# The first experts' opening gate and up products issued in the attention's last pair

## The chip, the cores and the metric

The kernel runs on all 8 cores of one Trainium2 chip (two dies of four cores). Each core works on its own eighth of the batch, 16 sequences, and no core speaks with another. The metric is the device time in microseconds of the slowest core. Engines are named as in the profile: PE (TensorE matmuls), PEld (its weight loads), DVE (VectorE), ACT (ScalarE), POOL (GpSimd) and SP (SyncE, which issues DMAs).

## The reference, cut to what matters

A two-layer model on x of 128 sequences of 64 tokens, width 128. Each layer is a gated cross attention and a gated mixture of experts:

```
x = x + tanh(g_xattn[0]) * attention_0(layernorm(x), ctx, ctx)
x = x + tanh(g_ffn[0])   * experts_0(layernorm(x))
x = x + tanh(g_xattn[1]) * attention_1(layernorm(x), ctx, mask)
x = x + tanh(g_ffn[1])   * experts_1(layernorm(x))
```

The change touches the seam between the first two lines. experts_0 is:

```
logits  = flat @ gate_w.T ; scores = sigmoid(logits)      # 32 experts
groups of 4 experts are ranked, 4 of 8 groups kept, then the 8 best experts
combine = the 8 scores over their sum, 0 elsewhere
h_e     = silu(flat @ wg_e.T) * (flat @ wu_e.T)           # 64 wide per expert
out     = sum_e combine[:, e] * (h_e @ wd_e.T) + shared expert
```

All 32 experts are computed densely and weighted by combine.

## The kernel before, in words

A core has 1024 tokens: 8 tiles of 128, which the attention takes as 4 pairs (N = 4) and the experts as 2 groups of 512 tokens. The stages attention_0, experts_0, attention_1, experts_1 are blocks of hand-written instruction queues, one per engine. Each engine runs its queue in order; semaphores join them. At the end of a block all engines meet (the profile's line L378), so nothing of the next block starts before the last engine has finished. PSUM tensors belong to a block: attention_0's `scores` (four banks) is given up before experts_0 takes its own `gate` and `up` (two banks each).

**End of attention_0 (last pair, i = 3).** While the last pair's softmax is made, the first group's tokens (pairs 0 and 1) are already complete, so their layer norm and the experts' front end are woven in. PE turns z (`f0.turn_z`, L145) into bank 0 of `scores` (called `front`), ACT copies it to `zT_hi` and `zT` (L150, L151), DVE makes `zT_lo` (L155), PE makes the router's logits (L162) into the same bank, ACT takes their sigmoid (L225, `read_logits`). Then PE does the rest of the last pair: `turn(3,0)` (eight transposes of the probabilities, L733), `weigh_values(3,0)` (sixteen small products, L747), `turn(3,1)`, `output(3,0)` (L757), `weigh_values(3,1)`, `output(3,1)`. Between them stand copies on ACT, in this order: `keep_turned(3,0)` (two, L622, from bank `turned` to `probsT`), a dummy Silu that loads ACT's table (L684), `keep_heads(3,0)` (L635), `keep_turned(3,1)`, `keep_heads(3,1)`. Meanwhile DVE ranks groups and experts (L182 to L256) and ends with the combine weights in `f0.masked`.

**experts_0** runs 34 steps g: for each of two groups, 16 steps of two experts and one of the shared expert. A product is three matmuls of 512 columns (high times high, high times low, low times high; `product`, L849 to L851). Per step: PE makes gate (bank g % 2) and up (bank g % 2), spreads the combine weights over rows (`spread_weights`, L878), ACT makes `gated` by Silu (L965), DVE makes `raised` = up * gated (L1020) and `hidden` = spread * raised (L1002), ACT and POOL split hidden into a high and a low part (L955, L938), and four steps later PE adds the down product to `out_sum` (L868 to L870). With two banks each, the gate of step g waits for `gated` of g-2 and the up of step g waits for `raised` of g-2.

Before step 0 DVE splits the combine weights in two parts (`split_weights`, L207, L209), adds the attention's last output to x (L1008) and makes layer-norm statistics and variance of group 1 (L61 to L75). PE turns the weights (`f0.turn_weights`, L169) after step 0's products and ACT keeps them (`f0.keep_weights`, L175) after step 0's Silu. Behind steps 0 to 3 DVE also refines group 1's inverse root (L92 to L104) and normalizes it (`f0.normalize(dve, 1)`, L114); PE turns this z (`f0.turn_z(pe, 1)`, L145) behind the down product of step 5.

Of the kernel before, what the change touches and what calls it, by code (L numbers as in the profile page):

```python
# [16 lines left out]
F32 = mybir.dt.float32  # L17
# [7 lines left out]
P = 128  # L25
# [347 lines left out]
def attention_0(nc, s, a):  # L373
# [4 lines left out]
    with ExitStack() as ctx:  # L378
# [3 lines left out]
        def ps(name, shape, dt=F32):  # L382
            return ctx.enter_context(nc.psum_tensor("a0_" + name, shape, dt))
# [16 lines left out]
        mask_rows = sb("mask_rows", [NT, P], U8)  # L400
        pick = s.fa.z[:, :, :].rearrange("p t c -> p (t c)")[:, 0:E0 + E1]

        scores = ps("scores", [P, 2, 2, 4, 2, S])
        turned = ps("turned", [P, 2, 512])
        late = s.late
        early = ps("early", [P, 512])
# [12 lines left out]
        block = ctx.enter_context(nc.Block())  # L419

        f0 = s.f0
        front = scores[:, 0, 0, :, :, :].rearrange("p g b j -> p (g b j)")
        attn_staging = s.fa.q[:, :, :].rearrange("p (u c) t -> p u (c t)", u=2)
        q_rows = 2 * P
        first_on_sync = [(qk_in[:, :], a["qk_in"]), (s.ctxT[:, 0:q_rows], a["ctxT"][:, 0:q_rows])]
# [267 lines left out]
        def _(pe):  # L693
# [98 lines left out]
            f0.turn_z(pe, 0, front)  # L792
            pe.wait_ge(rest_loaded, 16 * len(rest))
            f0.logits(pe, 0, front)
            turn(N - 1, 0)
            weigh_values(N - 1, 0)
            turn(N - 1, 1)
            output(N - 1, 0)
            weigh_values(N - 1, 1)
            output(N - 1, 1)  # L800


def experts_0(nc, s, a):
# [5 lines left out]
    with ExitStack() as ctx:  # L809
# [3 lines left out]
        def ps(name, shape, dt=F32):  # L813
            return ctx.enter_context(nc.psum_tensor("e0_" + name, shape, dt))

        def sem(name):
            return ctx.enter_context(nc.semaphore("e0_" + name))
# [2 lines left out]
        hidden_hi, hidden_lo = sb("hidden_hi", [P, RING, 512], F32R), sb("hidden_lo", [P, RING, 512], F32R)  # L820
        yT = sb("yT", [P, 512])

        gate, up, spread = ps("gate", [P, 2, 512]), ps("up", [P, 2, 512]), ps("spread", [P, 2, 512])
        out_sum, turned = s.late, ps("turned", [P, 512])
        attended = s.late[:, 2 * P:4 * P]

        gate_mm, up_mm, spread_mm, down_mm = sem("gate_mm"), sem("up_mm"), sem("spread_mm"), sem("down_mm")
        gated_ready, raised_ready, hidden_ready = sem("gated_ready"), sem("raised_ready"), sem("hidden_ready")
        hidden_hi_ready, hidden_lo_ready, last_lo_ready = sem("hidden_hi_ready"), sem("hidden_lo_ready"), sem("last_lo_ready")
        yT_ready, y_mm, x_new, attended_added = sem("yT_ready"), sem("y_mm"), sem("x_new"), sem("attended_added")  # L830
# [7 lines left out]
        @block.tensor  # L838
        def _(pe):
            def turn_y():  # L840
                pe.wait_ge(yT_ready, 1)
                for t in range(4):
                    last = pe.transpose(turned[:, t * P:(t + 1) * P], yT[:, t * P:(t + 1) * P], s.ident[:, :])
                last.then_inc(y_mm, 1)

            def product(dst, n, col, m):
                w_hi, w_lo = s.w_hi[:, col:col + m], s.w_lo[:, col:col + m]
                hi, lo = s.zT_hi[:, n, :], s.zT_lo[:, n, :]
                pe.matmul(dst, w_hi, hi, start=True, stop=False)  # L849
                pe.matmul(dst, w_hi, lo, start=False, stop=False)  # L850
                return pe.matmul(dst, w_lo, hi, start=False, stop=True)  # L851

            def down_product(g):
                n, j = g // C0, g % C0
                m, col = rows(j), DOWN0 + j * D
                w_hi, w_lo = s.w_hi[0:m, col:col + D], s.w_lo[0:m, col:col + D]
                hi, lo = hidden_hi[0:m, g % RING, :], hidden_lo[0:m, g % RING, :]
                if g < STEPS - 2:
                    pe.wait_ge(hidden_lo_ready, g + 1)
                else:  # L860
                    pe.wait_ge(last_lo_ready, g - STEPS + 3)
                if g in (7, 12):
                    pe.wait_ge(chunk_ready, 1 if g == 7 else 2)
                if g == 0:
                    pe.wait_ge(attended_added, 1)
                elif j == 0:
                    pe.wait_ge(yT_ready, n)
                pe.matmul(out_sum[:, :], w_hi, hi, start=(j == 0), stop=False)  # L868
                pe.matmul(out_sum[:, :], w_hi, lo, start=False, stop=False)
                pe.matmul(out_sum[:, :], w_lo, hi, start=False, stop=(j == C0 - 1)).then_inc(down_mm, 1)  # L870

            def spread_weights(g):
                n, j = g // C0, g % C0
                if j == 0:
                    pe.wait_ge(f0.weights_ready, n + 1)
                if g > 1:
                    pe.wait_ge(hidden_ready, g - 1 if j >= 2 else g - 2)
                pe.matmul(spread[:, j % 2, :], s.pick0[:, 2 * j:2 * j + 2, :].rearrange("p e i -> p (e i)"),  # L878
                          s.weightsT[:, n, :], start=True, stop=True).then_inc(spread_mm, 1)

            def next_q(c):
                if c > 0:
                    pe.wait_ge(fa.q_ready, c)
                else:
                    pe.wait_ge(fa.zT_ready, 1)
                fa.make_q(pe, c, turned)

            for g in range(STEPS):
                n, j = g // C0, g % C0
                m = rows(j)  # L890
                if g > 1:
                    pe.wait_ge(gated_ready, g - 1)
                product(gate[0:m, g % 2, :], n, GATE0 + j * P, m).then_inc(gate_mm, 1)
                if g > 0 and (g - 1) % C0 < C0 - 1:
                    spread_weights(g - 1)
                if g > 1:
                    pe.wait_ge(raised_ready, g - 1)
                product(up[0:m, g % 2, :], n, UP0 + j * P, m).then_inc(up_mm, 1)
                if g == 0:
                    f0.turn_weights(pe, 0, turned)  # L900
                if n == 1 and 12 <= j < 16:
                    next_q(j - 12)
                if g >= LAG:
                    down_product(g - LAG)
                if n == 0 and j == 5:
                    f0.turn_z(pe, 1, turned)
                if n == 0 and j == 7:
                    f0.logits(pe, 1, turned)
                if n == 0 and j == 16:
                    f0.turn_weights(pe, 1, turned)  # L910
                if n == 1 and j == 5:
                    turn_y()
                if n == 1 and j == 11:
                    pe.wait_ge(x_new, 1)
                    fa.turn_z(pe, 0, turned)
            pe.wait_ge(fa.q_ready, 4)
            fa.turn_z(pe, 1, turned)
            for g in range(STEPS - LAG, STEPS):
                down_product(g)
# [25 lines left out]
        @block.scalar  # L945
        def _(act):
            def keep_y():
                act.wait_ge(down_mm, C0)
                act.activation(yT[:, :], out_sum[:, :], ACT.Copy, bias=0.0).then_inc(yT_ready, 1)

            def hidden_high(g):
                act.wait_ge(hidden_ready, g + 1)
                if g >= RING:
                    act.wait_ge(down_mm, g - RING + 1)
                act.activation(hidden_hi[:, g % RING, :], hidden[:, g % RING, :], ACT.Copy, bias=0.0).then_inc(hidden_hi_ready, 1)  # L955

            for g in range(STEPS):
                n, j = g // C0, g % C0
                m = rows(j)
                if n == 1 and j == LAG:  # L960
                    keep_y()
                act.wait_ge(gate_mm, g + 1)
                if g > 1:
                    act.wait_ge(raised_ready, g - 1)
                act.activation(gated[0:m, g % 2, :], gate[0:m, g % 2, :], ACT.Silu, bias=0.0).then_inc(gated_ready, 1)  # L965
                if g == 0:
                    f0.keep_weights(act, 0, turned[:, :])
                if g >= 2:
                    hidden_high(g - 2)
                if n == 1 and 12 <= j < 16:  # L970
                    fa.keep_q(act, 0, j - 12, turned[:, :])
                if n == 0 and j == 6:
                    f0.high_part(act, 1, turned[:, :])
                if n == 0 and j == 8:
                    f0.score(act, 1, turned[:, :])
                if n == 1 and j == 0:
                    f0.keep_weights(act, 1, turned[:, :])
                if n == 1 and j == 11:
                    fa.high_part(act, 0, turned[:, 0:2 * P])
            hidden_high(STEPS - 2)  # L980
            hidden_high(STEPS - 1)
            fa.high_part(act, 1, turned[:, 0:2 * P])

        @block.vector
        def _(dve):
# [27 lines left out]
            for g in range(STEPS):  # L1013
                n, j = g // C0, g % C0
                m = rows(j)
                dve.wait_ge(gated_ready, g + 1)
                dve.wait_ge(up_mm, g + 1)
                if g > 1:
                    dve.wait_ge(hidden_ready, g - 1)
                dve.tensor_tensor(raised[0:m, g % 2, :], up[0:m, g % 2, :], gated[0:m, g % 2, :], ALU.mult).then_inc(raised_ready, 1)  # L1020
# [679 lines left out]
def build(nc, a, out):  # L1700
    s = Shared()
    s.out = out
    with ExitStack() as ctx:
# [42 lines left out]
        s.ln = LayerNorm(nc, s, ctx)  # L1746
        s.f0, s.f1, s.fa = Front0(nc, s, ctx), Front1(nc, s, ctx), FrontA(nc, s, ctx)
        s.late = ctx.enter_context(nc.psum_tensor("late", [P, 512], F32))
        with nc.sbuf_tensor("pick0", [P, E0, I0], F32R) as s.pick0, nc.sbuf_tensor("kept_staging", [P, CHUNK0], F32) as s.kept_staging:
            attention_0(nc, s, a)  # L1750
            experts_0(nc, s, a)
        s.work = ctx.enter_context(nc.psum_tensor("work", [P, 3, 512], F32))
# [88 lines left out]
```

## Time and profile before

| what | value |
| --- | --- |
| median of 3 runs (lowest to highest) | 359.84 us (359.72 to 361.64) |
| the profiled execution's own time | 361.65 us |
| its span on the slowest core, core 5 | 359.9 us |
| spans of the 8 cores | 355.3 to 359.9 us |
| busy in the span: PE, PEld, DVE, ACT, POOL | 88%, 71%, 73%, 60%, 39% |
| attention_0 ends, experts_0's first matmul (core 5) | 78.25 us |

The span runs from the first to the last instruction of one core; the execution's own time is 1.8 us more. Busy shares are means over stages with different limits. The granted clock is the share of full speed that TensorE was allowed: 1.00 is 2.4 GHz and 0.50 is 1.2 GHz. A merged timeline row gives the start of the first instruction and the time to the end of the last. A matmul's duration is longer than the distance to the next one, since they are pipelined.

### The profile page before, as it was taken

To read this page: it belongs to the slowest core of one execution; us is meant where nothing else is said; L and a number is where in the kernel's file an instruction comes from. 1 tells how busy PE (TensorE), PEld (TensorE's weight loads), DVE (VectorE), ACT (ScalarE), POOL (GpSimd) and SP (SyncE) were. 2 spreads that over 40 slices of the span, in tenths; PEclk is the share of its full clock that TensorE was granted. 3 is DMA by queue.
4 is the path that set the end of the run, shared out by engine and by line. 5 is a ranking of instruction groups with operands and counts; after the bars stand their busy time and mean duration, and the time that the engine had idled before them with its cause. 6 is when DMAs were issued, how large, how long until landed. Compare 5 with 4: busy or idle time off the path is not lost. (4 is left out here: it accounts for less than half of the span.)

```text
span 359.9 us, 7122 instructions; the slowest of 8 cores (355.3 to 359.9 us)
## 1 busy us (share of the span) xinstructions
PE 317.3 (88%) x2682; PEld 254.2 (71%) x2682; DVE 264.3 (73%) x563; ACT 217.7 (60%) x372; POOL 140.2 (39%) x110
## 2 busy tenths in 40 slices
PE   0659879589999989899988999889699999999994
PEld 0447757567777758586877988768678787888883
DVE  2478668878768656855598939889459898777876
ACT  1676885555564644454485583746488778777770
POOL 3088777404655895342555675735000000000000
PEclk9998989789999999999999999999799999999998
DMA  4940422000000000000310322200025000700000
GB/s 128 273 113 4 131 76 73 2 1 2 0 0 3 1 1 2 0 1 0 118 60 9 113 59 64 59 4 2 2 46 190 2 0 5 204 30 29 2 1 29
DMA packets 7570, 16.51 MB, mean 46 GB/s; under 512 B 2016, under 2 KB 2656, under 8 KB 7536
## 3 DMA queue, kind: packets, MB, share of 16 engines
q1 hardware_dynamic: 5952, 11.80, 11.2%
q0 software_dynamic: 1152, 4.19, 3.9%
q8 instruction: 21, 0.34, 0.4%
q10 hardware_dynamic: 432, 0.07, 0.1%
q14 instruction: 13, 0.11, 0.1%
HBM read 15.50 MB, written 0.56 MB: 45 GB/s over the span
## 5 line engine op out<-in xcount | busy, mean ns | idle before, releaser
L938 POOL TENSOR_TENSOR e_hidden_lo<-e_hidden,e_hidden_hi 128x512 fp32r<-128x512 f32 x32 | 41.6, 1302 | 42.9 <-ACT e_hidden_hi L955 42.6
L1649 DVE TENSOR_TENSOR e_hidden_lo<-e_active,e_hidden_hi 128x512 fp32r<-128x512 f32 x64 | 43.6, 690 | 13.1 <-ACT e_hidden_hi L1609 11.4
L1618 ACT ACTIVATE e_active<-work,b_sb 128x512 f32<-128x512 f32 x48 | 32.8, 688 | 13.9 <-PE work L1764 13.8
L1020 DVE TENSOR_TENSOR e_raised<-e_up,e_gated 128x512 f32<-128x512 f32 (+1 forms) x34 | 23.4, 689 | 23.2 <-PE e_up L851 17.5
L965 ACT ACTIVATE e_gated<-e_gate 128x512 f32<-128x512 f32 (+1 forms) x34 | 20.2, 595 | 21.5 <-PE e_gate L851 21.3
L955 ACT ACTIVATE e_hidden_hi<-e_hidden 128x512 fp32r<-128x512 f32 x34 | 21.3, 629 | 19.3 <-DVE e_hidden L1002 19.1
L1609 ACT ACTIVATE e_hidden_hi<-e_active 128x512 fp32r<-128x512 f32 x48 | 29.9, 623 | 0.0
L723 PE MATMUL a_scores<-a_kz,a_qm 128*128 128x256 f32 x64 | 21.0, 487 | 3.2 <-ACT a_qm L615 3.2
L1308 ACT ACTIVATE a_probs<-a_probs 128x1024 f32<-128x1024 f32 x8 | 8.5, 1063 | 22.5 <-DVE a_probs L1194 22.5
L1002 DVE TENSOR_TENSOR e_hidden<-e_spread,e_raised 128x512 f32<-128x512 f32 x32 | 21.7, 680 | 0.0
L465 POOL TENSOR_TENSOR a_probs<-a_probs,a_rden 128x1024 f32<-128x1024 f32 x8 | 15.2, 1902 | 12.7 <-DVE a_rden L540 12.7
L1762 PE MATMUL work<-zT_hi,w_hi 128*128 128x512 f32 x48 | 19.5, 407 | 0.1
L723 PEld LDWEIGHTS a_scores<-a_kz,a_qm 128*128 128x128 f32 x64 | 15.0, 245 | 6.6 <-ACT a_qm L615 3.9
L1763 PE MATMUL work<-zT_lo,w_hi 128*128 128x512 f32 x48 | 19.0, 396 | 0.0
L1764 PE MATMUL work<-zT_hi,w_lo 128*128 128x512 f32 x48 | 19.0, 396 | 0.0
L1161 POOL TENSOR_TENSOR w_lo<-a_staging,w_hi 128x1024 fp32r<-128x1024 f32 x6 | 14.3, 2384 | 9.3 <-issue 9.3
L1142 POOL TENSOR_TENSOR a_probs<-a_probs,a_rden 128x512 f32<-128x512 f32 x14 | 14.2, 1037 | 5.0 <-DVE a_rden L1201 5.0
L868 PE MATMUL late<-e_hidden_hi,w_hi 128*128 128x512 f32 (+1 forms) x34 | 14.2, 416 | 1.3 <-POOL e_hidden_lo L938 1.1
L878 PE MATMUL e_spread<-weightsT,pick 128*128 128x512 f32 x32 | 13.3, 417 | 1.4 <-DVE e_hidden L1002 1.4
L849 PE MATMUL e_gate<-zT_hi,w_hi 128*128 128x512 f32 (+1 forms) x34 | 14.1, 414 | 0.3 <-PEq L378 0.3
L538 DVE TENSOR_REDUCE a_den<-a_probs 128x16 f32<-128x1024 f32 x8 | 9.7, 1213 | 6.0 <-ACT a_probs L629 6.0
L851 PE MATMUL e_gate<-zT_hi,w_lo 128*128 128x512 f32 (+1 forms) x34 | 13.5, 396 | 0.0
(273 smaller groups left out, 986.3 us busy)
## 6 DMA issues: line engine op xcount, KB each, us to landing
a_staging<-in_w_moe POOLq DMA_DIRECT2D x8, 512.0 KB, 4.1
e_spread<-f_rows SPq DMA_DIRECT2D x16, 256.0 KB, 6.1
fa_q<-in_w_attn SPq DMA_DIRECT2D x4, 512.0 KB, 7.1
kept_staging<-in_w_moe SPq DMA_DIRECT2D x3, 640.0 KB, 6.6
a_staging<-in_w_moe SPq DMA_DIRECT2D x2, 640.0 KB, 6.5
out<-x_sb SPq DMA_DIRECT2D x2, 256.0 KB, 2.0
x_sb<-in_x SPq DMA_DIRECT2D x1, 384.0 KB, 8.7
ctxT_sb<-in_ctxT SPq DMA_DIRECT2D x1, 384.0 KB, 7.5
```

The costliest lines, as they stand in the source:

```text
L723: last = pe.matmul(scores[:, t, half, :, b, :], q, kz[:, 2 * t + b, :, :], start=True, stop=True)
L938: pool.tensor_tensor(hidden_lo[:, g % RING, :], hidden[:, g % RING, :], hidden_hi[:, g % RING, :].bitcast(F32), ALU.subtract).then_inc(hid ...
L955: act.activation(hidden_hi[:, g % RING, :], hidden[:, g % RING, :], ACT.Copy, bias=0.0).then_inc(hidden_hi_ready, 1)
L965: act.activation(gated[0:m, g % 2, :], gate[0:m, g % 2, :], ACT.Silu, bias=0.0).then_inc(gated_ready, 1)
L1002: dve.tensor_tensor(hidden[:, g % RING, :], spread[:, j % 2, :], raised[:, g % 2, :], ALU.mult).then_inc(hidden_ready, 1)
L1020: dve.tensor_tensor(raised[0:m, g % 2, :], up[0:m, g % 2, :], gated[0:m, g % 2, :], ALU.mult).then_inc(raised_ready, 1)
L1609: act.activation(hidden_hi[:, g % RING, :], active[:, g % 4, :], ACT.Copy, bias=0.0).then_inc(hi_ready, 1)
L1618: act.activation(active[:, q % 4, :], up_bank(q), ACT.Gelu, bias=s.b1[:, q:q + 1]).then_inc(active_ready, 1)
L1649: dve.tensor_tensor(lo, active[:, g % 4, :], hi.bitcast(F32), ALU.subtract).then_inc(lo_ready, 1)
L1762: pe.matmul(up_bank(q), w_hi, z_hi, start=True, stop=False)
L1763: pe.matmul(up_bank(q), w_hi, z_lo, start=False, stop=False)
L1764: pe.matmul(up_bank(q), w_lo, z_hi, start=False, stop=True).then_inc(s.up_mm, 1)
```

## The change

The four PSUM banks become one tensor `banks` that lives through attention_0 and experts_0. In the attention it is the scores; in the experts its banks 0 and 1 are gate, 2 and 3 are up. `front` moves from bank 0 to bank 1. Two gate and two up products (steps 0 and 1) leave experts_0 and are issued in the attention's last pair: gate 0 and up 0 behind the logits, up 1 behind `turn(3,0)`, gate 1 behind `output(3,0)`. experts_0 starts with the turning of the combine weights on PE, and ACT keeps them ahead of the first Silu. DVE, POOL and SP get no other order.

```diff
 # attention_0
-        scores = ps("scores", [P, 2, 2, 4, 2, S])
+        scores = s.banks[:, :, :].rearrange("p (t h) (g b j) -> p t h g b j", t=2, g=4, b=2)
-        front = scores[:, 0, 0, :, :, :].rearrange("p g b j -> p (g b j)")
+        front = s.banks[:, 1, :]
 # its PE queue
             f0.logits(pe, 0, front)
+            pe.wait_ge(w_split, 2)
+            s.gate_product(pe, 0)
+            s.up_product(pe, 0)
             turn(N - 1, 0)
+            s.up_product(pe, 1)
             weigh_values(N - 1, 0)
             turn(N - 1, 1)
             output(N - 1, 0)
+            pe.wait_ge(f0.read_logits, 1)
+            s.gate_product(pe, 1)
             weigh_values(N - 1, 1)
             output(N - 1, 1)
 # experts_0
-        gate, up, spread = ps("gate", [P, 2, 512]), ps("up", [P, 2, 512]), ps("spread", [P, 2, 512])
+        gate, up, spread = s.banks[:, 0:2, :], s.banks[:, 2:4, :], ps("spread", [P, 2, 512])
 # its PE queue
+            f0.turn_weights(pe, 0, turned)
             for g in range(STEPS):
                 if g > 1:
                     pe.wait_ge(gated_ready, g - 1)
-                product(gate[0:m, g % 2, :], n, GATE0 + j * P, m).then_inc(gate_mm, 1)
+                    s.product(pe, gate[0:m, g % 2, :], n, GATE0 + j * P, m).then_inc(s.gate_mm, 1)
                 if g > 0 and (g - 1) % C0 < C0 - 1:
                     spread_weights(g - 1)
                 if g > 1:
                     pe.wait_ge(raised_ready, g - 1)
-                product(up[0:m, g % 2, :], n, UP0 + j * P, m).then_inc(up_mm, 1)
-                if g == 0:
-                    f0.turn_weights(pe, 0, turned)
+                    s.product(pe, up[0:m, g % 2, :], n, UP0 + j * P, m).then_inc(s.up_mm, 1)
 # its ACT queue
+            f0.keep_weights(act, 0, turned[:, :])
             for g in range(STEPS):
                 act.wait_ge(s.gate_mm, g + 1)
                 act.activation(gated[0:m, g % 2, :], gate[0:m, g % 2, :], ACT.Silu, bias=0.0).then_inc(gated_ready, 1)
-                if g == 0:
-                    f0.keep_weights(act, 0, turned[:, :])
 # build
+        def product(pe, dst, n, col, m):
+            w_hi, w_lo = s.w_hi[:, col:col + m], s.w_lo[:, col:col + m]
+            hi, lo = s.zT_hi[:, n, :], s.zT_lo[:, n, :]
+            pe.matmul(dst, w_hi, hi, start=True, stop=False)
+            pe.matmul(dst, w_hi, lo, start=False, stop=False)
+            return pe.matmul(dst, w_lo, hi, start=False, stop=True)
+        def gate_product(pe, j):
+            product(pe, s.banks[:, j, :], 0, GATE0 + j * P, P).then_inc(s.gate_mm, 1)
+        def up_product(pe, j):
+            product(pe, s.banks[:, 2 + j, :], 0, UP0 + j * P, P).then_inc(s.up_mm, 1)
```

## Rows read from the trace of the kernel before

**Rows 1.** Cores view: span and mean granted clock of the slowest core.
```profile
core 5: 359.9 us, clock 0.969
```

**Rows 2.** Timeline, PE: start, duration, line, operation, count, idle before; attention's end.
```profile
59.23 1.09 PE L733 MATMUL a_turned<-ident_sb,a_probs 128*128 128x128 f32 x8
...
68.24 1.89 PE L162 MATMUL a_scores<-f_router,zT 128*128 128x32 f32 x8 [1.99 <-DVE zT_lo L155]
69.94 1.95 PE L733 MATMUL a_turned<-ident_sb,a_probs 128*128 128x128 f32 x8
71.82 1.41 PE L747 MATMUL late<-a_probsT,a_vz 128*32 128x128 f32 x16
73.16 1.83 PE L733 MATMUL a_turned<-ident_sb,a_probs 128*128 128x128 f32 x8
74.92 0.97 PE L757 MATMUL late<-a_v_in,a_heads 128*64 128x64 f32 x16
75.82 0.64 PE L747 MATMUL late<-a_probsT,a_vz 128*32 128x128 f32 x16
76.97 0.97 PE L757 MATMUL late<-a_v_in,a_heads 128*64 128x64 f32 x16 [0.51 <-ACT a_heads L635]
```

**Rows 3.** Windows view, PE: stretch, its length, busy, granted clock, DMA share, GB/s.
```profile
27.00:30.00 3.00, 3.00 (x11) 0.50 0.02 5
...
68.00:74.00 6.00, 5.66 (x36) 0.50 0.00 0
74.00:75.00 1.00, 1.00 (x7) 0.64 0.00 0
...
256.00:262.00 6.00, 5.24 (x24) 0.50 0.00 0
```

**Rows 4.** Timeline, ACT, in the attention's last pair.
```profile
71.92 0.60 ACT L622 ACTIVATE a_probsT<-a_turned 128x512 f32<-128x512 f32 x1 [0.26 <-PE a_turned L733]
72.54 1.28 ACT L684 ACT_TABLE_LOAD   x1
...
74.31 1.32 ACT L622 ACTIVATE a_probsT<-a_turned 128x512 f32<-128x512 f32 x2
76.53 0.39 ACT L635 ACTIVATE a_heads<-late 128x256 f32<-128x256 f32 x1 [0.90 <-PE late L747]
```

**Rows 5.** Timeline, DVE, from the last ranking step to group 1's z.
```profile
76.98 0.29 DVE L256 TENSOR_TENSOR f_masked<-f_masked,f_total 128x128 f32<-128x128 f32 x1 [0.38 <-issue]
78.25 0.23 DVE L207 CAST f_parts<-f_masked 128x128 fp32r<-128x128 f32 x1 [0.98 <-PEq L378]
78.56 0.29 DVE L209 TENSOR_TENSOR f_parts<-f_masked,f_parts 128x128 fp32r<-128x128 f32 x1
...
81.13 0.69 DVE L1020 TENSOR_TENSOR e_raised<-e_up,e_gated 128x512 f32<-128x512 f32 x1 [0.16 <-issue]
...
88.22 2.10 DVE L114 TENSOR_SCALAR z<-x_sb,ln_mean,ln_rstd 128x128 f32<-128x128 f32 x4
```

**Rows 6.** Timeline, PE, at the start of experts_0 and at group 1's turn.
```profile
78.25 0.47 PE L849 MATMUL e_gate<-zT_hi,w_hi 128*128 128x512 f32 x1 [0.32 <-PEq L378]
...
79.72 0.60 PE L169 MATMUL e_turned<-ident_sb,f_parts 128*64 128x128 f32 x4
...
90.38 0.66 PE L145 MATMUL e_turned<-ident_sb,z 128*128 128x128 f32 x4 [0.33 <-DVE z L114]
```

**Rows 7.** Waits view, DVE from 78.5 to 90.3: who waited, for whom, us, times, longest.
```profile
DVE e_raised L1020 <- issue: 0.5, 3, 0.2
DVE e_raised L1020 <- PE e_up L851: 0.2, 1, 0.2
```

**Rows 8.** Windows view, all engines, 78.25 to 90.38: PE, PEld, DVE, ACT, POOL busy.
```profile
78.25:90.38 12.13, 11.79 (x52) 9.01 (x52) 10.43 (x35) 5.99 (x10) 3.98 (x3) 1.00 0.01 1
```

**Rows 9.** Timeline, PE, two neighbouring 256-column matmuls under the low clock.
```profile
259.03 0.41 PE L1426 MATMUL late<-a_o_lo,attn_hi 128*128 128x256 f32 x1
259.25 0.41 PE L1427 MATMUL late<-a_o_hi,attn_lo 128*128 128x256 f32 x1
```

More of the change, by code:

```diff
@@ L821, in experts_0 @@
         yT = sb("yT", [P, 512])
-        gate, up, spread = ps("gate", [P, 2, 512]), ps("up", [P, 2, 512]), ps("spread", [P, 2, 512])
+        gate, up, spread = s.banks[:, 0:2, :], s.banks[:, 2:4, :], ps("spread", [P, 2, 512])
         out_sum, turned = s.late, ps("turned", [P, 512])
         attended = s.late[:, 2 * P:4 * P]
-        gate_mm, up_mm, spread_mm, down_mm = sem("gate_mm"), sem("up_mm"), sem("spread_mm"), sem("down_mm")
+        spread_mm, down_mm = sem("spread_mm"), sem("down_mm")
         gated_ready, raised_ready, hidden_ready = sem("gated_ready"), sem("raised_ready"), sem("hidden_ready")
@@ L844, in turn_y @@
                 last.then_inc(y_mm, 1)
[L846 to L851, printed above, removed]
             def down_product(g):
@@ L961, in _ @@
                     keep_y()
-                act.wait_ge(gate_mm, g + 1)
+                act.wait_ge(s.gate_mm, g + 1)
                 if g > 1:
@@ L1016, in _ @@
                 dve.wait_ge(gated_ready, g + 1)
-                dve.wait_ge(up_mm, g + 1)
+                dve.wait_ge(s.up_mm, g + 1)
                 if g > 1:
@@ L1748, in build @@
         s.late = ctx.enter_context(nc.psum_tensor("late", [P, 512], F32))
-        with nc.sbuf_tensor("pick0", [P, E0, I0], F32R) as s.pick0, nc.sbuf_tensor("kept_staging", [P, CHUNK0], F32) as s.kept_staging:
+        def product(pe, dst, n, col, m):
[4 more added lines that the diff above has]
+            return pe.matmul(dst, w_lo, hi, start=False, stop=True)
+        s.gate_mm, s.up_mm = [ctx.enter_context(nc.semaphore("e0_" + name)) for name in ("gate_mm", "up_mm")]
+        def gate_product(pe, j):
+            product(pe, s.banks[:, j, :], 0, GATE0 + j * P, P).then_inc(s.gate_mm, 1)
+        def up_product(pe, j):
+            product(pe, s.banks[:, 2 + j, :], 0, UP0 + j * P, P).then_inc(s.up_mm, 1)
+        s.product, s.gate_product, s.up_product = product, gate_product, up_product
+        with nc.sbuf_tensor("pick0", [P, E0, I0], F32R) as s.pick0, nc.sbuf_tensor("kept_staging", [P, CHUNK0], F32) as s.kept_staging, nc.psum_tensor("banks", [P, 4, 512], F32) as s.banks:
             attention_0(nc, s, a)
```

## The prediction, made before the changed kernel was run

> **What bounds the kernel now.** I read the cores view first: core 5 sets the profiled time [rows 1], so all rows are core 5's. The change sits at the seam between attention_0 and experts_0, so the next views are the timelines of PE, ACT and DVE around 78.25 us, where the block ends. What to see there is who arrives last. DVE finishes its ranking at 77.27 and then stands 0.98 us until the block's meeting point [rows 5]; PE finishes at 77.94 and its first expert product starts at 78.25, 0.31 later [rows 2, 6]. So in the last pair PE's queue sets the end, and DVE has 0.67 us to spare. From the logits on PE has no gap over 0.1 us until 76.46, where it waits 0.51 for ACT's copy [rows 2]: work put into this queue isn't put into a hole.
>
> Then the windows view: the granted clock is 0.50, that is 1.2 GHz, from 68 to 74 and 0.64 on the mean of 74 to 75, which puts the return to 2.4 GHz at about 74.7 [rows 3]. Ahead of it PE had stood idle, the last 1.99 us before the logits [rows 2]. Eight transposes take 1.95 and 1.83 us here, and 1.09 under the full clock [rows 2].
>
> Last, who sets the pace after 78.25. Call the block's start T. PE looks full, 11.79 of 12.13 us up to 90.38 [rows 8], but it waits there 0.33 for z from DVE [rows 6], and DVE has waited 0.7 us in all since 78.5, of which 0.2 for PE [rows 7]. DVE's queue (split, attended add, variance, then raised, hidden and a refinement per step, then the normalizing that ends at 88.22 + 2.10 = 90.32) [rows 5] is one chain of work that begins at T. PE is full because it has just as much to do, not because the chain needs it to be.
>
> **The change part by part.** Six matmuls behind the logits (gate 0, up 0). Their banks are free and their weights split long before: POOL splits both pieces in its queue ahead of probabilities that PE has already turned. Zero wait, then; their cost is their length. A 256-column matmul follows its neighbour in 0.21 us under the low clock [rows 9]; 512 columns are twice that, 0.43 as an estimate. 6 x 0.43 = 2.56 us, so `turn(3,0)` starts at 69.94 + 2.56 = 72.50 instead of 69.94. Bounds: at the full clock the six products and their starts took 79.72 - 78.25 = 1.47 us [rows 6]; the clock row says that low is the nearer end [rows 3].
>
> From there, with the clock's return left at 74.7:
> - `turn(3,0)`: 1.95 [rows 2], ends 74.45; PE can issue again at 74.25.
> - up 1: one matmul low, two full, 0.43 + 2 x 0.25 = 0.93, to 75.2. It hides behind ACT's second copy of the turned probabilities, 74.5 to 75.1 (0.60 [rows 4]). Without that cover it would cost its 0.7 to 0.9.
> - `weigh_values(3,0)`: 0.64 at full clock where it was 1.41 [rows 2], to 75.85; the next transposes may start 0.25 before its end.
> - `turn(3,1)`: 1.09, 75.6 to 76.7.
> - ACT: from the table load's start to the end of `keep_heads(3,0)` it was 74.31 - 72.54 = 1.77 [rows 4]. The load was hidden behind slow transposes; now it starts at 75.1 and `keep_heads` ends at 76.85, so it is the late one, by 0.15.
> - `output(3,0)`: 76.9, PE free at 77.7 (0.97 less the overlap [rows 2]). ACT's next two copies take 1.32 [rows 4], to 78.15.
> - gate 1: 3 x 0.25 = 0.75, to 78.5. Part of it hides behind those copies; 0.35 sticks out. The wait that it brings is void: ACT's queue has the sigmoid ahead of copies that are done by then.
> - `weigh_values(3,1)` 0.64, copy 0.39 with its hops 0.46 [rows 4], `output(3,1)` 0.97 [rows 2]: 79.15, 79.6, 80.6.
>
> PE ends at 80.6 where it was 77.94: **+2.7 us** until T. It is less than the 4.0 of all twelve matmuls because `weigh_values(3,0)` and `turn(3,1)` move behind the clock's return, worth 0.8 each. DVE, whose split sits in the next block, now stands 3.6 us instead of 0.98.
>
> In experts_0 twelve matmuls go, some 12 x 0.25 = 2.9 us of PE's time. What is late next? Weights: split (0.6), turned (0.6), kept (0.6) [rows 5, 6, 4], so kept at about T + 1.95, where ACT then makes Silu 0 to T + 2.55. DVE comes to `raised(0)` at 81.13 = T + 2.88 in any case [rows 5], since its own adds and variance precede it. So ACT's new order costs nothing (0.33 of cover; without it, what exceeds that) and the ready products gain nothing at `raised(0)`. At `raised(1)` the wait for up 1 goes, under 0.2 us [rows 7]; I take 0.1. After that every `raised` finds its product: up 2 can end at T + 4.4 and DVE wants it at T + 6. z is ready at T + 12.07 as before, and PE, now early, waits there about a microsecond and in smaller pieces ahead of it. **PE's 2.9 us become waits.** Nothing behind z moves: PE stands at the same place as before, at the same distance from T.
>
> No row prices how the clock falls afterwards. The low stretch at 256 to 262 is over 6 us long where that around 27 to 30 is about half as long [rows 3]; with all work behind T shifted, it may be shorter or another longer. Three microseconds at 0.50 instead of 1.00 cost at most half of themselves: bounds -1.5 and +1.5. I take 0, as no row says which.
>
> Sum: +2.7 - 0.1 = **+2.6 us**. Against the profiled execution, 359.9 of span and 1.8 around it, this is 361.65 + 2.6 = 364.25. That execution is the highest of three, 1.8 above the median, for low stretches elsewhere or for other causes outside the edit; on the median it is 359.84 + 2.6 = 362.4.
>
> **The rivals.** *The clock returns early.* The low stretch of 68 to 74.7 is twice as long as that of 27 to 30 [rows 3]; were it cut in half, at 71.3, only logits and the first products run low. Then the same list gives: gate 0 and up 0 to 72.05 (three at 0.43, three at 0.25, 71.2 being about the turn), `turn(3,0)` 1.09 to 73.15, ACT's second copy to 73.75, table load and `keep_heads` 1.77 to 75.5, `output(3,0)` from 75.55 with PE free at 76.35, ACT's two copies to 76.85, gate 1 to 77.1, then 0.64, 0.46 and 0.97 to 79.2. That is +1.3 until T and +1.2 in all, 361.0: not slower by what can be measured. It decides if PE's work between 68 and 71.3 suffices. For it: full-width products replace transposes there. Against: logits and transposes filled that half without a gap [rows 2] and the clock stayed down. The Trainium skill ("TensorE: Matmul & The Clock Gate", Part 4) says that PE's transposes are not counted as busy work as matmuls are. By that rule this rival would come true, 361.0; the trace speaks against it in part, since the clock came back at 74.7 after a stretch that was half transposes [rows 2, 3].
>
> *The experts give the time back.* If z isn't what PE waits for, the 2.9 us return whole: 2.7 - 2.9 = -0.2, 359.6, no change. The place is L145 at T + 12.1; it decides from the point at which DVE's chain is shorter than PE's work. For it: PE's wait there is only 0.33, and z's normalizing took 2.10, longer than four short instructions need. Against: DVE waited 0.7 in 12 us [rows 7], so even with a short normalizing no more than some 1.7 can come.
>
> *PE's new idle time lowers the clock again.* In the first 3 us of experts_0 PE has about half its time to do. A low stretch there is mostly covered by DVE's pace; one that meets the first down products costs up to 3 us x 0.5 = 1.5: 363.9.
>
> **How the numbers follow.** Forecast 0.65, clock early 0.17, given back 0.08, clock lower again 0.10. The range leaves out most of the given-back case and takes in the early clock and, of the bounds -1.5 and +1.5, what reaches 1.3 above the forecast: 360.7 to 363.7. Half a per cent, about what a measurement of this kernel can tell from no change, is 1.8 us: slower begins at 361.64. The forecast (0.57 of its 0.65) and the last rival give 0.67 slower; the early clock, the given-back case and the forecast's low end 0.30 same; 0.03 faster.
>
> **What would show it.** In the changed profile: the six products behind the logits 0.43 apart and the clock at 0.50 until some 6.5 us after the logits' start (early clock: until 3); the table load ending last ahead of `keep_heads(3,0)`; the first expert instruction 2.7 later than 78.25; DVE's wait at the meeting point 3.6; z at T + 12.07 and PE waiting for it about 1 us instead of 0.33; total PE idle in the first 12 us near 3. The forecast is wrong if PE's distance from T to L145 shrinks, or if the low stretch has another length.

## The result, and the profile after

The changed kernel takes 363.03 us, median of 7 runs, against 359.84 before: a ratio of 1.0088 (95% interval 1.0067 to 1.0108), 3.2 us slower. Ratios here leave out executions in a slower state of the chip, in which one die's clock was lower (one of these seven, 370.97). The profiled execution is 363.01, with a span of 361.2 on its slowest core, core 4. All rows of after are that core's unless a core is named. Distances are taken from the logits' first matmul (L162) or from T, the start of experts_0's work, since the absolute times of cores differ by 2 us and more.

PE timeline after, end of the attention to the start of experts_0; L1749 to L1751 are the three matmuls of a product (L849 to L851 before):

```profile
68.51 1.89 PE L162 MATMUL banks<-f_router,zT 128*128 128x32 f32 x8 [1.99 <-DVE zT_lo L155]
70.21 0.78 PE L1749 MATMUL banks<-zT_hi,w_hi 128*128 128x512 f32 x1
70.78 0.63 PE L1750 MATMUL banks<-zT_lo,w_hi 128*128 128x512 f32 x1
71.21 0.63 PE L1751 MATMUL banks<-zT_hi,w_lo 128*128 128x512 f32 x1
...
72.92 1.91 PE L733 MATMUL a_turned<-ident_sb,a_probs 128*128 128x128 f32 x8
74.48 0.67 PE L1749 MATMUL banks<-zT_hi,w_hi 128*128 128x512 f32 x1
...
75.54 0.64 PE L747 MATMUL late<-a_probsT,a_vz 128*32 128x128 f32 x16
76.12 1.10 PE L733 MATMUL a_turned<-ident_sb,a_probs 128*128 128x128 f32 x8
77.29 0.97 PE L757 MATMUL late<-a_v_in,a_heads 128*64 128x64 f32 x16
78.18 0.50 PE L1749 MATMUL banks<-zT_hi,w_hi 128*128 128x512 f32 x1
...
79.08 0.65 PE L747 MATMUL late<-a_probsT,a_vz 128*32 128x128 f32 x16
80.23 0.97 PE L757 MATMUL late<-a_v_in,a_heads 128*64 128x64 f32 x16 [0.50 <-ACT a_heads L635]
```

Against [rows 2]: the same order with four products between. The six behind the logits stand 0.43 apart, the first 0.57, and `turn(3,0)` starts 4.41 behind the logits' start where it was 1.70. The second `turn` takes 1.10, no longer 1.83. PE ends 12.7 behind the logits' start; it was 9.7.

The granted clock in the same stretch (windows view, PE: stretch, length, busy, clock), to set against [rows 3]:

```profile
69.00:74.00 5.00, 5.00 (x19) 0.50 0.00 0
74.00:75.00 1.00, 1.00 (x6) 0.56 0.00 0
75.00:76.00 1.00, 1.00 (x19) 1.00 0.00 0
```

The clock is back at about 74.9, 6.4 behind the logits' start, as late as before (over the eight cores 5.9 to 6.9, where it was 5.7 to 6.6), though PE had no gap since the logits.

ACT, DVE and again PE, timelines after, with the rows that answer to [rows 4], [rows 5] and [rows 6]:

```profile
74.86 0.60 ACT L622 ACTIVATE a_probsT<-a_turned 128x512 f32<-128x512 f32 x1 [0.26 <-PE a_turned L733]
75.48 1.28 ACT L684 ACT_TABLE_LOAD   x1
76.77 0.20 ACT L684 ACTIVATE scratch<-scratch 1x1 f32<-1x1 f32 x1
76.88 0.36 ACT L635 ACTIVATE a_heads<-late 128x256 f32<-128x256 f32 x1
```

```profile
81.52 0.23 DVE L207 CAST f_parts<-f_masked 128x128 fp32r<-128x128 f32 x1 [3.94 <-PEq L378]
...
91.47 2.09 DVE L114 TENSOR_SCALAR z<-x_sb,ln_mean,ln_rstd 128x128 f32<-128x128 f32 x4
```

```profile
93.62 0.66 PE L145 MATMUL e_turned<-ident_sb,z 128*128 128x128 f32 x4 [0.49 <-DVE z L114]
```

DVE stands 3.94 us at the block's end (0.98 before). From T = 81.52 to PE's turn of group 1's z it is 12.10 us; it was 12.13. Over the eight cores this distance is 12.10 to 12.12 after and 12.10 to 12.13 before, while T lies 12.9 to 13.1 behind the logits after and 9.6 to 10.1 before. So the loss is made ahead of T, and nothing of it has come back at group 1's turn, although PE has less to do up to there. The windows view of all engines from T to that turn, to set against [rows 8]:

```profile
81.52:93.62 12.10, 10.10 (x40) 6.62 (x40) 10.42 (x35) 5.62 (x10) 3.98 (x3) 1.00 0.01 1
```

PE runs twelve matmuls fewer and is busy 10.10 us instead of 11.79; DVE's 10.42 is what it was.

### The profile page after: what moved, and what is told of

Read it like the earlier page. It is cut to its first block and busy times, and to the rows that moved or that the text cites. A ratio compares the mean times of both kernels' runs of the same rounds, so it can differ in the third digit from the quotient of the medians.

```text
span 361.2 us, 7122 instructions; the slowest of 8 cores (358.3 to 361.2 us)
## 1 busy us (share of the span) xinstructions
PE 317.3 (88%) x2682; PEld 253.6 (70%) x2682; DVE 263.2 (73%) x563; ACT 216.4 (60%) x372; POOL 140.2 (39%) x110
## 5 line engine op out<-in xcount | busy, mean ns | idle before, releaser
L1646 DVE TENSOR_TENSOR e_hidden_lo<-e_active,e_hidden_hi 128x512 fp32r<-128x512 f32 x64 | 43.6, 690 | 13.1 <-ACT e_hidden_hi L1606 11.4
L1017 DVE TENSOR_TENSOR e_raised<-banks,e_gated 128x512 f32<-128x512 f32 (+1 forms) x34 | 23.4, 689 | 23.2 <-PE banks L1751 17.4
L964 ACT ACTIVATE e_gated<-banks 128x512 f32<-128x512 f32 (+1 forms) x34 | 20.0, 592 | 18.2 <-PE banks L1751 17.3
L1749 PE MATMUL banks<-zT_hi,w_hi 128*128 128x512 f32 (+1 forms) x68 | 28.6, 420 | 0.0
L1751 PE MATMUL banks<-zT_hi,w_lo 128*128 128x512 f32 (+1 forms) x68 | 27.3, 401 | 0.0
L1750 PE MATMUL banks<-zT_lo,w_hi 128*128 128x512 f32 (+1 forms) x68 | 27.2, 399 | 0.0
L723 PE MATMUL banks<-a_kz,a_qm 128*128 128x256 f32 x64 | 21.0, 487 | 3.2 <-ACT a_qm L615 3.2
L465 POOL TENSOR_TENSOR a_probs<-a_probs,a_rden 128x1024 f32<-128x1024 f32 x8 | 15.2, 1901 | 13.5 <-DVE a_rden L540 13.5
L723 PEld LDWEIGHTS banks<-a_kz,a_qm 128*128 128x128 f32 x64 | 15.0, 247 | 6.5 <-ACT a_qm L615 3.9
L1776 PE MATMUL work<-zT_hi,w_hi 128*128 128x512 f32 x48 | 19.5, 407 | 0.1
L1749 PEld LDWEIGHTS banks<-zT_hi,w_hi 128*128 128x128 f32 (+1 forms) x68 | 13.0, 191 | 3.3 <-DVE e_raised L1017 0.4
```

What stands on the lines that cost most here:

```text
L723: last = pe.matmul(scores[:, t, half, :, b, :], q, kz[:, 2 * t + b, :, :], start=True, stop=True)
L1646: dve.tensor_tensor(lo, active[:, g % 4, :], hi.bitcast(F32), ALU.subtract).then_inc(lo_ready, 1)
L1776: pe.matmul(up_bank(q), w_hi, z_hi, start=True, stop=False)
```

## The experiments

Theory: each moved product costs the part of it that no wait in PE's queue hides in the last pair, and it is dear because the clock is low there; the PE time saved behind T becomes waits for DVE's chain. Rivals: the saved time returns; the low clock doesn't matter; another part of the edit is to blame.

**Half of the change, early pair.** Only gate 0 and up 0 move.

```diff
 # against the changed kernel; experts_0 makes step 1's products
-            s.up_product(pe, 1)
-            pe.wait_ge(f0.read_logits, 1)
-            s.gate_product(pe, 1)
```

> Only gate 0 and up 0 are moved, to the place behind the logits and ahead of turn(3,0); step 1's products stay in experts_0. Theory: six matmuls at 0.43 under the low clock stand on the path whole, 2.6, and little of it is won back by the clock's return; T minus the logits' start rises from about 9.8 to about 12.1, T to L145 stays at 12.1, the time rises by 2.2 us (0.6%): this pair carries most of the loss. Rival (the four products share the loss evenly): 1.6. Rival (the moved work returns): 2.3 - 1.4 = 0.9.

Ratio 1.0041 (1.0026 to 1.0057). T lies 12.0 behind the logits' start on the profile's core 4, 11.9 to 12.1 on all eight, as the theory had it; T to L145 stays 12.10. The time rose by 1.5 (0.9 to 2.0), less than T's 2.35. The granted clock far behind T bears on this (windows view, PE, one line each of cores 4 and 5):

```profile
252.00:268.00 16.00, 12.23 (x179) 0.89 0.05 4
252.00:268.00 16.00, 12.23 (x110) 1.00 0.26 82
```

The low stretch of [rows 3] at 256 to 262, near attention_1's end, is 3.4 us long on cores 0, 2, 3 and 4 of this profile, whose way from T to the end is 278.3 to 279.4, and absent on the other four, with 277.8 to 278.0. In the profile before it is 6.8 us long on cores 5 and 6 (281.1 and 281.6) and 3.4 on the other six (278.7 to 279.5). So what the way behind T gained in this profile goes with that stretch and is not work given back. What sets its length no run shows.

**Half of the change, late places.** Only gate 0 and up 0 move, to the places of gate 1 and up 1.

```diff
-            s.gate_product(pe, 0)
-            s.up_product(pe, 0)
             turn(N - 1, 0)
-            s.up_product(pe, 1)
+            s.up_product(pe, 0)
 ...
-            s.gate_product(pe, 1)
+            s.gate_product(pe, 0)
```

> Only two products are moved, gate 0 and up 0, to the two later places: up 0 behind turn(3,0), gate 0 behind output(3,0). Steps 1's products stay in experts_0. Theory (each product costs what of it sticks out of PE's queue in the last pair; PE time saved behind T becomes waits for DVE): nothing stands ahead of turn(3,0), up 0 hides mostly behind ACT's copies but runs under the low clock and delays turn(3,1) by 0.9, of which about half is won back by the clock's return; gate 0 adds 0.7. T minus the logits' start rises from about 9.8 to about 10.8, T to L145's turn stays at 12.1, the time rises by 0.9 us (0.25%). Rival (the moved work returns in the experts): T rises by 1.0, the distance from T to L145 falls by 1.4, the time falls by 0.4.

Ratio 1.0043 (1.0021 to 1.0065), some 1.5 us. T rose to 11.1 to 11.6 behind the logits, 1.7 more than before over the cores' medians, where 1.0 was expected; T to L145 stayed 12.1. PE timeline, core 5:

```profile
71.46 1.95 PE L733 MATMUL a_turned<-ident_sb,a_probs 128*128 128x128 f32 x8
73.06 0.78 PE L1749 MATMUL banks<-zT_hi,w_hi 128*128 128x512 f32 x1
73.63 0.63 PE L1750 MATMUL banks<-zT_lo,w_hi 128*128 128x512 f32 x1
74.06 0.63 PE L1751 MATMUL banks<-zT_hi,w_lo 128*128 128x512 f32 x1
74.61 1.08 PE L747 MATMUL late<-a_probsT,a_vz 128*32 128x128 f32 x16
75.63 1.54 PE L733 MATMUL a_turned<-ident_sb,a_probs 128*128 128x128 f32 x8
77.10 0.97 PE L757 MATMUL late<-a_v_in,a_heads 128*64 128x64 f32 x16
77.99 0.50 PE L1749 MATMUL banks<-zT_hi,w_hi 128*128 128x512 f32 x1
...
78.89 0.64 PE L747 MATMUL late<-a_probsT,a_vz 128*32 128x128 f32 x16
```

The second turn starts 75.63 - 71.46 = 4.17 behind the first, against 73.16 - 69.94 = 3.22 [rows 2]: up 0 costs 0.95 there, as expected. What was missed comes behind it. Gate 0 takes 0.90 (77.99 to 78.89), not 0.7. And the clock came back later in this profile, 6.55 behind the logits over the cores' medians against 5.95 before. Between cores on which it came back alike (core 3 here, 6.5; core 5 before, 6.5) T rose by 1.4. The two halves cost 2.35 and 1.7 in T, the whole 3.25, so the costs of the places don't simply add.

**The clock kept up.** Fourteen matmuls whose result nobody reads, around `turn_z`, in both kernels.

```diff
+            pe.wait_ge(shifted, 2 * N)
+            warm(6)      # 512-column matmuls into bank 3 of the scores
             f0.turn_z(pe, 0, front)
+            warm(8)
```

> The changed kernel with the same fourteen idle matmuls. Theory (the low clock is what makes the moved products dear): six products behind the logits stand 0.23 apart instead of 0.43, logits and transposes take half, PE ends about when DVE's ranking does; T minus the logits' start falls from 13.0 to about 9.8, the time comes back to the kernel before within 0.3 us: -0.3 against before, -3.4 against the changed kernel. T to L145 stays 12.1. Rival (the length of PE's queue costs as much without the low clock): T falls by only the logits' and transposes' part, about 1.5, and the time stays 1.5 above before.

Ratio to before 0.9994 (0.9977 to 1.0011): the loss of 0.88% is gone. PE timeline and clock, core 1:

```profile
69.42 1.05 PE L162 MATMUL banks<-f_router,zT 128*128 128x32 f32 x8
70.30 0.48 PE L1756 MATMUL banks<-zT_hi,w_hi 128*128 128x512 f32 x1
70.62 0.39 PE L1757 MATMUL banks<-zT_lo,w_hi 128*128 128x512 f32 x1
70.85 0.39 PE L1758 MATMUL banks<-zT_hi,w_lo 128*128 128x512 f32 x1
```

```profile
68.00:74.00 6.00, 5.85 (x48) 1.00 0.00 0
74.00:77.00 3.00, 2.77 (x31) 1.00 0.00 0
```

The products stand 0.23 apart, the first 0.32, and T lies 79.53 - 69.42 = 10.1 behind the logits, 2.9 less than in the changed kernel. That is 0.4 above the kernel before, whose own logits and transposes ran low; it is 0.7 above the kernel before with the same idle matmuls (9.4, next run). So the moved products cost 0.7 in T at full clock, where they cost 3.25 with the clock low.

> The kernel before with fourteen idle matmuls of 512 columns in PE's empty time ahead of and behind turn_z (6 and 8), written to a scores bank that nothing reads again. Theory: the granted clock stays at 1.00 through the last pair; logits, transposes and value products take half; PE then ends about 2 us earlier than before, and DVE's ranking (end at 77.3 of the trace before) sets the block's end: T comes 0.6 earlier, time -0.6 us (-0.2%). Rival (the low clock costs nothing there, since other engines' copies set the pace): T unchanged, 0.

Ratio 1.0022 (1.0005 to 1.0039): slower, not faster. T came earlier, 77.93 - 68.49 = 9.44 behind the logits, with DVE last; over the cores' medians that is 0.3 earlier, half of what was foreseen. But PE was done 1.8 us before that, and (PE timeline and clock, core 4):

```profile
77.94 0.56 PE L856 MATMUL e_gate<-zT_hi,w_hi 128*128 128x512 f32 x1 [1.79 <-PEq L378]
78.29 0.63 PE L857 MATMUL e_gate<-zT_lo,w_hi 128*128 128x512 f32 x1
...
91.54 0.66 PE L145 MATMUL e_turned<-ident_sb,z 128*128 128x128 f32 x4 [0.33 <-DVE z L114]
```

```profile
74.00:77.00 3.00, 1.65 (x34) 1.00 0.00 0
...
78.00:81.00 3.00, 3.00 (x9) 0.53 0.02 5
```

Behind that idle time the clock fell, and the first products of experts_0 ran low: T to L145 is 13.5 to 13.7 on five of eight cores. On cores 2 and 7 PE stood idle as long, the clock stayed at 1.00 and T to L145 is 12.1; what decides no run shows. The expectation had no place for where the next low stretch would come.

**What holds PE at L145.** First, one DVE step, the split of the combine weights, moves into DVE's wait at the attention's end.

```diff
             f0.over_their_sum(dve)          # attention_0
+            f0.split_weights(dve, 0, f0.masked[:, :, :])
 ...
-            f0.split_weights(dve, 0, f0.masked[:, :, :])   # experts_0
```

> The kernel before with one step of DVE moved: the splitting of the combine weights (L207, L209, about 0.6 us) stands at the end of DVE's queue in the attention block, where DVE waited 0.98 for PE. Theory (from T on DVE's chain sets when PE can turn z): that chain is 0.6 shorter, but PE's own work up to there was only 0.33 shorter than the chain, so the distance from T to L145's turn falls from 12.12 to 11.8, by 0.3. T may come up to 0.05 later. Time -0.3 us, too little for the measurement. Rival (PE's work sets that distance): it stays at 12.1, or falls by less than 0.1.

> The changed kernel with the same move of the splitting into DVE's 3.9 us of waiting. Theory: PE now has about 2.9 us less to do up to L145, so it follows DVE's chain all the way; the distance from T to L145's turn falls by the whole 0.6, from 12.1 to 11.5, twice what it gives in the kernel before. Time -0.6 us against the changed kernel, +2.6 against before. Rival (PE's work sets that distance): 12.1 stays.

Ratios 0.9980 (0.9963 to 0.9997) for the kernel before with the move and 1.0046 (1.0028 to 1.0063) for the changed one, where 1.0072 was expected and 1.0088 had been without it. The distances tell more than the times. In the changed kernel T to L145 falls to 11.47 to 11.48 on every core, the whole 0.6. In the kernel before it stays at 12.10 to 12.12 (on core 6, 90.94 less the meeting's end at 78.82), where 11.8 was expected. DVE's timeline there shows why:

```profile
81.08 0.69 DVE L1020 TENSOR_TENSOR e_raised<-e_up,e_gated 128x512 f32<-128x512 f32 x1 [0.16 <-issue]
...
82.88 0.69 DVE L1020 TENSOR_TENSOR e_raised<-e_up,e_gated 128x512 f32<-128x512 f32 x1 [0.78 <-PE e_up L852]
```

`raised(1)` now waits 0.78 for PE's up 1, where it waited 0.2 [rows 7]. So before, two chains of nearly the same length ended at `raised(1)`: DVE's adds and PE's four products. T itself comes 0.3 later over the cores' medians (10.06 behind the logits against 9.75), as DVE now ends 9.70 to 9.75 behind them. Neither distance shows the 0.2% by which the time fell; its cause is open.

Second, the guess and the refinements of group 1's inverse root are left out, so that group 1 is scaled by another number and DVE's chain is shorter.

> The kernel before without the guess and the three refinements of group 1's inverse root behind steps 0 to 3 (left out, so that group 1 is scaled by another number). DVE's chain from T to z is about 2.5 us shorter. Theory: PE's own work then sets the distance from T to L145's turn: 12.12 falls by its wait of 0.33 to 11.8 and no further. Time -0.3 us. Rival (PE's work is not near the bound): it falls by 2.5.

> The changed kernel without the same guess and refinements (left out, so that group 1 is scaled by another number). Theory: now the work that the change took from PE can show: the distance from T to L145's turn falls from 12.1 to 9.6 to 10.0, some 2 us more than in the kernel before with the same work left out, and the loss against that kernel shrinks from 3.2 to about 1.2 us. Rival (the PE time is lost for another reason, such as the spreading of weights or the banks): it falls no more than in the kernel before, and the loss stays at 3.

```diff
-                    if j == 0:
-                        s.ln.guess(dve, 4, 4)
-                    if j in (1, 2, 3):
-                        s.ln.refine(dve, 4, 4)
```

T to L145 falls to 11.6 to 11.7 before, and after to 10.63 to 10.67 on five cores (core 1, 89.98 - 79.33 = 10.65); on the other three a low stretch of the clock lies there and it is 12.0. So up to 1.0 us of PE's time shows once DVE's chain is shorter, not the 2 expected. The times show little of it: ratios 0.9971 (0.9957 to 0.9985) and 1.0047 (1.0017 to 1.0077) leave 0.76% between the two kernels, where 0.88% was.

**More room for DVE.** The split early, attended add and variance behind the first two steps, z and what hangs on it two steps later.

```diff
                     if j == 0:
-                        s.ln.guess(dve, 4, 4)
-                    if j in (1, 2, 3):
+                        add_attended()
+                    if j == 1:
+                        s.ln.variance(dve, 4, 4)
+                        s.ln.guess(dve, 4, 4)
+                    if j in (2, 3, 4):
                         s.ln.refine(dve, 4, 4)
-                    if j == 3:
+                    if j == 5:
                         f0.normalize(dve, 1)
 ...
-                if n == 0 and j == 16:      # PE
+                if n == 1 and j == 0:
                     f0.turn_weights(pe, 1, turned)
```

> The kernel before with more room for DVE at the experts' start: the splitting of the combine weights at the end of DVE's attention queue, the attended add behind raised(0), variance and guess behind step 1, refinements behind steps 2 to 4, normalizing behind step 5, and everything that hangs on group 1's z (turn, logits, ranking, weights) two steps later. The products stay in the experts. Theory: PE's own work was within 0.33 of DVE's chain, so with DVE's chain out of the way PE gains its waits and no more: -0.3 to -0.7 us against before. Rival (DVE alone sets the pace): -2.

> The changed kernel with the same room for DVE; the kept weights go behind Silu 0 again, so that the ready products are used at once. Theory (the PE time taken out of the experts was turned into waits by DVE's chain): now about 2 of the 2.9 us come back: T minus the logits' start stays 13.0, the time lies 1.0 to 1.5 above before, 2 below the changed kernel. Rival (the work taken out of the experts is worth nothing at their start, for example since gates and ups must wait for two banks): it stays at 2.5 or more above before.

Ratios 1.0077 (1.0056 to 1.0099) and 1.0143 (1.0107 to 1.0180): both slower than the kernel before. Yet at the start the edit did what it was made for (PE timelines, room_before on core 6, then room_after on core 4, each from T to L145):

```profile
76.92 0.47 PE L850 MATMUL e_gate<-zT_hi,w_hi 128*128 128x512 f32 x1 [0.47 <-PEq L378]
95.07 0.60 PE L145 MATMUL e_turned<-ident_sb,z 128*128 128x128 f32 x4
```

```profile
81.67 0.60 PE L169 MATMUL e_turned<-ident_sb,f_parts 128*64 128x128 f32 x4 [0.32 <-PEq L378]
97.94 0.60 PE L145 MATMUL e_turned<-ident_sb,z 128*128 128x128 f32 x4
```

L145, now two steps later in both queues, has no wait ahead of it in either. It stands 18.1 to 18.2 behind T on all eight cores with the products in the experts and 16.2 to 16.3 with them moved: with DVE's chain out of the way 1.9 us of PE's 2.9 come back. PE's later waits in the second kernel (waits view, PE from 80 to 140, core 4: us in total, times, longest) name what went wrong:

```profile
PE e_turned L169 <- DVE f_parts L209: 2.7, 1, 2.7
PE e_spread L878 <- DVE e_hidden L1001: 2.4, 2, 1.9
```

With z two steps later the second group's combine weights are ready too late for PE's turn of them. The wait of 2.7 stands in both kernels and costs more than was won. Behind it the clock fell to 0.50 for 3.4 us on all eight cores with the products moved, and on core 4 alone without, where it cost 1.5 (95.1 from T to the last down product, 93.6 to 93.7 on the others). An estimate from these distances comes near both times: T's 0.3 and the wait make 3.0 where 2.8 was measured; T's 3.25, less 1.9, with the wait and 1.5 for the clock make 5.5 where 5.1 was.

> The changed kernel with room for DVE, with the fourteen idle matmuls around turn_z that keep the clock at 1.00, and with ACT's load of the Silu table directly behind the sigmoid. Theory: both losses are gone at once: T minus the logits' start is about 10.0 instead of 13.0 (9.75 before), and about 2 us come back behind T: -1.8 us against before (-0.5%), faster than both kernels. Rival: a low stretch of the clock behind T, harmless while DVE set the pace, now falls on PE's path and costs up to 1.5: -0.3.

> The kernel before with the same room, the same idle matmuls and the same earlier table load; the products stay in the experts. It tells what the moved products are worth in surroundings that suit them. Theory: in the last pair PE ends long before DVE, so T follows DVE's ranking and split at about 10.0 behind the logits; PE stands idle ahead of T and the clock falls there, as it did with the idle matmuls alone, and PE has 2.9 us more to do behind T: about +1 us against before, 2.5 to 3 above the same kernel with the products moved. Rival (the moved products are worth nothing): equal to it within 0.5.

Ratios 1.0085 (1.0063 to 1.0107) for the kernel with the products moved and 1.0140 (1.0116 to 1.0165) for the other. Neither beats the kernel before; the edit has the same flaw. But the pair differs only in the change itself, with T at 10.03 to 10.09 behind the logits in both, and there the kernel with moved products is 0.55% or 2.0 us faster. Not all of that is PE's saved time: T to L145 is 16.2 to 16.3 against 18.1 to 18.2 on five cores, and 19.5 on cores 2, 5 and 7 of the kernel with the products in the experts, where a low stretch of 3.4 us begins ahead of T. These three have the longest way from T to the end (284.3 to 284.4; the other five 280.8 to 283.2, the kernel with moved products 279.6 to 282.3).

## Why the prediction held, and where it missed

The forecast was +2.6, 362.4; it is +3.2, 363.0, inside the range, slower by more than half a per cent.

- *PE sets T.* It did; DVE's wait grew to 3.94 (3.6 said).
- *Six matmuls at 0.43.* Measured 0.43, the first 0.57: 2.71, not 2.56. The estimate doubled a 256-column row; it had no row for the first product behind another kind of matmul, nor for the first behind small matmuls later (0.34, not 0.25).
- *What hides.* The table load did end last ahead of `keep_heads(3,0)`. The end of PE came 0.3 later than listed, 12.7 behind the logits' start against 80.6 - 68.24 = 12.4. The mis-sized terms are the six products, `output(3,0)`, which holds PE for 0.89 (0.8 listed), and gate 1, which takes 0.90 (0.75 listed). The list also lets `turn(3,1)` start 0.25 before the value products end, where [rows 2] show 0.07 and the trace after 0.06; the table load covered this slip. (The list's own terms for all twelve matmuls add up to 4.2, not 4.0; nothing hangs on it.) Between the two profiled cores T moved 13.00 - 10.01 = 2.99. Over the cores' medians it is 3.25, because core 5's clock returned among the latest of the eight before and its T was late for it (10.01 against a median of 9.75): the same list from a middle core gives more.
- *The clock's return.* As said, 6.4 behind the logits' start. The rival of an early return did not come: with full-width products in place of transposes the clock stayed at 0.50 as long. By the Trainium skill ("TensorE: Matmul & The Clock Gate", Part 4: PE-mode transpose) PE's transposes are not counted as busy work as matmuls are; the early return that the prediction drew from it is not in this trace, where the clock came back 6.4 behind the logits' start in both kernels.
- *The clock afterwards, taken as 0.* No row gave a reason for it, and it held in part by luck. The one row used was core 5's, whose low stretch at 256 to 262 lasts 6.8 us; on six of the eight it is 3.4. After, it is 3.4 on all eight, with 279.3 to 279.7 from T to the end. So the profiled executions differ by 1.4 us only (361.65 and 363.01), though T moved by 3, and taking the medians as the base was what made +2.6 come near.
- *PE's 2.9 us become waits.* T to L145 stayed 12.1 on every core; the 0.1 taken off for `raised(1)` did not show. By the busy row PE's waits are 12.10 - 10.10 = 2.0 where nearly 3 were said, and only 0.49 of them at L145 itself, not about 1; the early ones are at the turning and the spreading of the weights. The busy row counts each matmul to its modelled end and so hides short waits. By the distance between starts, 47 matmuls of 512 columns at 0.23 and one turn of weights at 0.35 leave 0.96 of 12.12 before, and 35 leave 3.70 of 12.10 after: 2.7 of the 2.9 became waits.
- *"PE is full because it has just as much to do, not because the chain needs it to be"* was the step that failed. The split's early place gave nothing in the kernel before and 0.6 in the changed one: PE's up 1 held `raised(1)` as tightly as DVE's own adds. The conclusion survived because freeing one of two equal chains gains nothing.
- *A low stretch behind T is mostly covered.* It came on cores 5 and 6, some 3 to 7 us behind T, at no price up to L145. Core 6, windows and PE timeline, T at 79.06:

```profile
83.00:85.00 2.00, 2.00 (x6) 0.50 0.03 8
```

```profile
91.18 0.65 PE L145 MATMUL e_turned<-ident_sb,z 128*128 128x128 f32 x4
```

91.18 - 79.06 is 12.12, as on the other cores.

## What to carry to other kernels

Price a matmul by the clock of the place it goes to: the same six took 1.5 us at one place and 2.7 at another, and fourteen throwaway matmuls ahead of them won the whole loss back. One execution's low stretch elsewhere can weigh nearly as much as the change; look for it on every core before a difference is explained. Before counting an engine's saved time, ask whether another chain of the same length ends at the same meeting; freeing one of two gives nothing. A step that is moved later needs its own consumers followed to the end, here 16 steps on.

## What was not expected of the hardware

Work that ended early went with a slower next stage: with the idle matmuls PE finished 1.8 us before DVE, and on five of seven such cores the clock fell to 0.50 for 3.4 us around the start of experts_0, at a price of 1.4 to 1.6 us. A matmul of 512 columns that comes first behind the logits, transposes or small products starts its successor 0.57 later under the low clock and 0.31 to 0.34 under the full one; behind another of its kind it is 0.43 and 0.23.

What stays open: a kernel that has the moved products, the clock kept up and room for DVE without the late second turn of weights was not tried. That it would beat the kernel before is argued from the 1.9 us that the last two pairs show, not shown.
